# Mask rows copied by VectorE, transfers signalled by part, blanks from step 3, and edits to fillers and experts

## The edit

- The constant rows 96 to 127 of `qs` and `ks` are no longer spread by ScalarE (one image of 8 repeats) and sent by SyncE in eight transfers of 256 KB. VectorE copies each stack's rows from `kmask` and `qmask`, one pair of copies in each of the steps 0 to 3.
- The stack transfers count on one semaphore for each part, not one for each stack of the ring; who overwrites a part waits for that part's transfers alone.
- The six transfers that blank the slots (877.5 KB each) go out in steps 3 to 8, not 1 to 6; the first weight loads and the first slot stores move back by two steps, and stores get eight semaphores.
- The 32 filling products of step 1, slot 4 become 5, the 8 of step 2, slot 6 become 4.
- The turning of the first group's maxima goes ahead of the `S` unit of its slot.
- Experts: `b2t` has a semaphore of its own and is loaded after the second expert's rows; `turned(e0, 1)` goes ahead of the last two `normalise`; the last two rows' product with ones, one fp32 product before, becomes two fp32r products of a high and a low part, which VectorE makes in two more operations.

```diff
-            fixed_rows(0)
-            fixed_rows(1)
...
-                    stack_rows(0, qp, qs[g.slot], Q_ROWS, d_q[g.slot])
+                    stack_rows(0, qp, qs[g.slot], Q_ROWS, d_q)     # .then_inc(done[part], 16)
...
-                if i == 1:
+                if i == BLANKS_AT:                                 # 3
                     sp.wait_ge(v_blank, 2)
...
-            STORES = {i: (i - 6,) for i in range(8, NG + 4)}
-            STORES[7], STORES[NG + 4] = (0, 1), (NG - 1,)
+            STORES = {i: (i - 6,) for i in range(12, NG + 4)}
+            STORES[9], STORES[10], STORES[11], STORES[NG + 4] = (0, 1), (2, 3), (4, 5), (NG - 1,)
...
                 def first_part(...):
-                    wait(act, stacked[before.slot], before.round(16 * TERMS, 16 * TERMS))
+                    wait(act, stacked[0], g.times(16 * len(rows[0])))
                 def second_part(...):
+                    wait(act, stacked[1], g.times(16 * len(rows[1])))
...
-            FILL = {(1, 1): 6, (1, 4): 32, (2, 6): 8, ...
+            FILL = {(1, 1): 6, (1, 4): 5, (2, 6): 4, ...
...
+                    if i == 2 and s == 4:
+                        turn_maxima(n, i, group(n, 0))
                     g, u = shift_unit(n, i, s, S_LAG)
...
+                def fixed_rows(ring):
+                    for stack, mask, made in ((ks[ring], kmask, p_kmask), (qs[ring], qmask, p_qmask)):
+                        dve.wait_ge(made, len(Q_MASK) + 2)
+                        dve.tensor_copy(stack[KS_ROWS:, :, :].rearrange("p h t -> p (h t)").rearrange(
+                                            "p (a t) -> p a t", t=S),
+                                        mask[KS_ROWS:, :].unsqueeze(1).to_broadcast([P - KS_ROWS, H * GB, S])
+                                        ).then_inc(v_fixed, 1)
...
                 if i < 2:
                     stats1(nxt)
+                if i == 0:
+                    fixed_rows(0)
                 maxima(0)
...
                 if i < 2:
                     norm1(nxt)
+                if 1 <= i < RING:
+                    fixed_rows(i)
                 maxima(3)
...
             load_extra(first, d_first[TURNS - 1])
             load_rows(expert(0, 1))
+            load_b2(first)
...
-                        wait(pe, v_acc, e.times(FC, FC))
-                        pe.matmul(bank[0:XR, 0:D], ones[:, :], acc[:, :], start=True, stop=True)...
+                        wait(pe, v_acch, e.times(1, 1))
+                        pe.matmul(bank[0:XR, 0:D], ones[:, :], acch[:, :], start=True, stop=False)
+                        wait(pe, v_accl, e.times(1, 1))
+                        pe.matmul(bank[0:XR, 0:D], ones[:, :], accl[:, :], start=False, stop=True)...
...
-                    dve.wait_ge(d_first[j // 2], 48 if j // 2 == TURNS - 1 else 16)
+                    dve.wait_ge(d_first[j // 2], 32 if j // 2 == TURNS - 1 else 16)
...
             turned(e0, 0)
+            turned(e0, 1)
             normalise(e0, 4)
             normalise(e0, 5)
-            turned(e0, 1)
             turned(e0, 2)
```

More of the change, by code:

```diff
@@ L35 @@
 RING = 4
+HOMES = 8
 UNITS = 8
@@ L123, in lm_block @@
         d_raw = [sem(f"d_raw{q}") for q in range(2)]
-        d_rows, d_slot, v_pos = sem("d_rows"), [sem(f"d_slot{i}") for i in range(RING)], sem("v_pos")
+        d_rows, d_slot, v_pos = sem("d_rows"), [sem(f"d_slot{i}") for i in range(HOMES)], sem("v_pos")
         def load_w1(eng, e, q, k):
@@ L182, in attention_phase @@
     BLANKS = 6
+    BLANKS_AT = 3
     SPREAD = E * SL // 96 // BLANKS
-    MASKS = 8
     Q_ROWS = ((0, 3, 2), (1, 5), (4,))
@@ L192, in attention_phase @@
         h = sb("h", [P, NB, ROW], F32)
-        pos = [sb(f"pos{i}", [P, GB], U32) for i in range(RING)]
+        pos = [sb(f"pos{i}", [P, GB], U32) for i in range(HOMES)]
         trib, constb = v["trib"], v["constb"]
@@ L238, in attention_phase @@
         osb = [sb(f"os{i}", [P, QUADS, S], F32) for i in range(GB)]
-        kmask8, qmask8 = (t[KS_ROWS:, :, :].rearrange("p a b -> p (a b)").bitcast(BF16) for t in osb)
         rec = sb("rec", [P, GB, H], F32)
@@ L260, in attention_phase @@
         d_g = [sem(f"d_g{i}") for i in range(RING)]
-        d_q = [sem(f"d_q{i}") for i in range(RING)]
-        d_k = [sem(f"d_k{i}") for i in range(RING)]
+        d_q = [sem(f"d_q_part{a}") for a in range(PARTS)]
+        d_k = [sem(f"d_k_part{a}") for a in range(PARTS)]
         d_sh = [sem(f"d_sh{i}") for i in range(RING)]
@@ L266, in attention_phase @@
         g_set, g_cst, v_cst = sem("g_set"), sem("g_cst"), sem("v_cst")
-        p_qmask, p_kmask, a_mask = sem("p_qmask"), sem("p_kmask"), sem("a_mask")
-        d_zero, d_fixed = ([sem(f"{n}{i}") for i in range(RING)] for n in ("d_zero", "d_fixed"))
+        p_qmask, p_kmask, v_fixed = sem("p_qmask"), sem("p_kmask"), sem("v_fixed")
+        d_zero = [sem(f"d_zero{i}") for i in range(RING)]
         v_xf, pe_id, v_idt, pe_w, a_wh, v_wl = (sem(n) for n in ("v_xf", "pe_id", "v_idt", "pe_w", "a_wh", "v_wl"))
@@ L333, in stack_rows @@
                     sp.dma_start(stacked[r:KS_ROWS:TERMS, :, :].rearrange("d (j c) t -> d j (c t)", c=KC),
[L334 to L343, removed]
-            fixed_rows(0)
-            fixed_rows(1)
+                                 parts[:, part].rearrange("p c t -> p (c t)")).then_inc(done[part], 16)
             def step(n, i):
@@ L355, in step @@
                     wait(sp, a_q1, g.times(1, 1))
-                    stack_rows(0, qp, qs[g.slot], Q_ROWS, d_q[g.slot])
+                    stack_rows(0, qp, qs[g.slot], Q_ROWS, d_q)
                     wait(sp, a_q2, g.times(1, 1))
-                    stack_rows(1, qp, qs[g.slot], Q_ROWS, d_q[g.slot])
+                    stack_rows(1, qp, qs[g.slot], Q_ROWS, d_q)
                     wait(sp, a_k1, g.times(1, 1))
-                    stack_rows(0, kp, ks[g.slot], K_ROWS, d_k[g.slot])
+                    stack_rows(0, kp, ks[g.slot], K_ROWS, d_k)
                     wait(sp, p_q3, g.times(1, 1))
-                    stack_rows(2, qp, qs[g.slot], Q_ROWS, d_q[g.slot])
+                    stack_rows(2, qp, qs[g.slot], Q_ROWS, d_q)
                     wait(sp, a_k2, g.times(1, 1))
-                    stack_rows(1, kp, ks[g.slot], K_ROWS, d_k[g.slot])
+                    stack_rows(1, kp, ks[g.slot], K_ROWS, d_k)
                     wait(sp, p_k3, g.times(1, 1))
-                    stack_rows(2, kp, ks[g.slot], K_ROWS, d_k[g.slot])
-                if 1 <= i < RING - 1:
-                    fixed_rows(i + 1)
-                if i == 1:
+                    stack_rows(2, kp, ks[g.slot], K_ROWS, d_k)
+                if i == BLANKS_AT:
                     sp.wait_ge(v_blank, 2)
                 for c in range(BLANKS):
-                    if i == c + 1:
+                    if i == BLANKS_AT + c:
                         sp.dma_start(slots[:, :].rearrange("(p a m) c -> p a (m c)", p=96, a=BLANKS)[:, c], blank
                                      ).then_inc(d_init, 16)
-                if i == BLANKS + 1:
+                if i == BLANKS_AT + BLANKS:
                     sp.wait_ge(d_init, 16 * BLANKS)
-                if BLANKS < i <= BLANKS + 4 * KC:
-                    e, quarter = divmod(i - BLANKS - 1, 2 * KC)
+                if 0 <= i - BLANKS_AT - BLANKS < 4 * KC:
+                    e, quarter = divmod(i - BLANKS_AT - BLANKS, 2 * KC)
                     load_half[quarter // KC](sp, e, e, quarter % KC)
@@ L409, in store_slots @@
                 pool.indirect_dma_start(out=slots[:, :],
-                                        out_offset=bass.IndirectOffsetOnAxis(ap=pos[g.slot][:, b:b + 1], axis=0),
+                                        out_offset=bass.IndirectOffsetOnAxis(ap=pos[g.off % HOMES][:, b:b + 1], axis=0),
                                         in_=h[:, GB * g.off + b, :], in_offset=None,
-                                        bounds_check=E * SL - 1, oob_is_err=False).then_inc(d_slot[g.slot], 16)
+                                        bounds_check=E * SL - 1, oob_is_err=False
+                                        ).then_inc(d_slot[g.off % HOMES], 16)
             def factors(g):
@@ L479, in step @@
                         wait(pool, a_q2, g.times(1, 1))
+                        wait(pool, d_q[2], g.times(16 * len(Q_ROWS[2])))
                         pool.tensor_tensor(qp[:, 2], qr[:, :, :], qp[:, 1], ALU.subtract).then_inc(p_q3, 1)
@@ L482, in step @@
                         wait(pool, a_k2, g.times(1, 1))
+                        wait(pool, d_k[2], g.times(16 * len(K_ROWS[2])))
                         pool.tensor_tensor(kp[:, 2], kr[:, :, :], kp[:, 1], ALU.subtract).then_inc(p_k3, 1)
@@ L486, in step @@
                         factors(g)
-                        if i < 2:
-                            gather(gathers.pop(0))
+                    if s == (0, 4)[i] if i < 2 else False:
+                        gather(gathers.pop(0))
                     if s == 7 and i == NG + 3:
@@ L513, in scalar @@
```

(77 more changed lines are left out.)

2 lines of the change are left out of this document (1 added, 1 removed).

## The program it belongs to

```python
h = table[x]
h = h + attention(layernorm(h))          # causal softmax over 128 tokens, 16 heads
xf = layernorm(h).reshape(4096, 256)
scores = softmax(xf @ wg)
top1 = argmax(scores)                    # one expert of 8 for each token
slot = top1 * capacity + rank            # rank within the expert; over capacity: dropped
y = gelu(eb @ W1 + b1) @ W2 + b2         # eb: rows of xf by slot
h = h + y[slot] * scores[top1]
```

## Where the time went without the edit

| | |
|---|---|
| time, median of 3 runs | 584.21 us (582.18 to 585.08) |
| profiled execution: time, span | 583.3 us, 581.6 us |
| PE busy | 542.6 us (93%) |
| DVE busy | 445.0 us (77%) |
| ACT busy | 329.3 us (57%) |
| POOL busy | 260.1 us (45%) |
| DMA | 74.94 MB, mean 129 GB/s |
| chain that ended last | PE 76%, DVE 9%, DMA 5%, issue 4% |

### One profiled run, no edit

The page is one execution under the profiler, slowest core; times in us unless marked ns, Lnnn a source line. Parts: engine busy times, 40 slices in busy tenths (PEclk is TensorE's granted clock), DMA queues, the critical chain, the costliest instruction groups (busy, mean ns, idle before and its releaser), DMA issues.

```text
span 581.6 us, 14307 instructions
## 1 busy us (share of the span) xinstructions
PE 542.6 (93%) x5179; PEld 463.7 (80%) x5179; DVE 445.0 (77%) x1196; ACT 329.3 (57%) x728; POOL 260.1 (45%) x346
## 2 busy tenths in 40 slices
PE   6987999999999999998888899999999999999991
PEld 3766777777878888776544899999999999999991
DVE  7355689999999999988565495959696887969550
ACT  3334666666766666664624674838392929375620
POOL 6645877777666767775552012030304030212121
PEclk9998999999999999998899899999999999999997
DMA  3889877665656656651123204233343324130000
GB/s 112 180 211 268 248 208 202 181 193 171 179 158 180 170 172 170 179 167 38 40 84 106 104 9 152 87 132 105 108 128 101 136 95 141 50 116 23 15 21 13
DMA packets 55349, 74.94 MB, mean 129 GB/s; under 512 B 8243, under 2 KB 47402, under 8 KB 54704
## 3 DMA queue, kind: packets, MB, share of 16 engines
q1 hardware_dynamic: 49264, 61.24, 36.4%
q0 software_dynamic: 5248, 12.66, 6.9%
q10 hardware_dynamic: 768, 0.13, 0.1%
HBM read 28.47 MB, written 19.10 MB: 82 GB/s over the span
## 4 chain that ended last, share of the span: by engine, by line
PE 76%; DVE 9%; DMA 5%; issue 4%; ACT 2%; POOL 2%; POOLq 0%; SPq 0%; ACTq 0%
PE M L685 13%; PE PV L1294 12%; PE S L1275 10%; PE C L1275 10%; PE M L1294 8%; PE PV L829 5%; PE C L721 5%; PE S L737 3%; PE M L627 3%; DMA qs<-nm 3%; DVE mx L915 2%; PE PV L634 2%; PE M L1240 2%; PE M L706 2%; DMA b2t<-in_L_ffn_b_dram 1%
## 5 line engine op out<-in xcount | busy, mean ns | idle before, releaser
L1167 POOL DMA_INDIRECT out_dram<-ys,xs x40 | 39.6, 991 | 211.4 <-DVE ys L1347 196.4
L531 ACT ACTIVATE pt<-C 128x512 f32<-128x512 f32 x128 | 76.2, 595 | 54.0 <-PE C L721 43.1
L473 POOL TENSOR_SCALAR_AFFINE_SELECT pt<-pt 128x512 f32<-128x512 f32 x128 | 81.3, 642 | 35.3 <-ACT pt L531 34.2
L1375 DVE TENSOR_TENSOR hl<-gl,hh 128x258 fp32r<-128x258 f32 (+1 forms) x128 | 62.7, 492 | 35.7 <-ACT hh L1208 32.3
L915 DVE TENSOR_REDUCE mx<-S 128x4 f32<-128x512 f32 x128 | 86.6, 681 | 4.2 <-PE S L737 4.2
L1215 ACT ACTIVATE gl<-S,biases 128x384 f32<-128x384 f32 (+1 forms) x64 | 33.9, 531 | 55.0 <-PE S L1275 54.0
L1208 ACT ACTIVATE hh<-gl 128x258 fp32r<-128x258 f32 (+1 forms) x128 | 59.2, 469 | 0.0
L829 PE MATMUL PV<-pt,va 128*32 128x128 f32 x1024 | 55.2, 289 | 2.7 <-ACT os L541 1.2
L721 PE MATMUL C<-qs,ks 97*128 97x128 bf16 x512 | 51.8, 225 | 3.7 <-DMA qs<-nm 3.7
L1294 PE MATMUL PV<-weh,hh 128*128 128x256 f32 x192 | 55.2, 287 | 0.0
L1294 PE MATMUL PV<-weh,hl 128*128 128x256 f32 x192 | 54.0, 281 | 0.0
(11 more groups left out here) (180 smaller groups left out, 1652.7 us busy)
## 6 DMA issues: line engine op xcount, KB each, us to landing
w_raw<-in_L_ffn_W_dram SPq DMA_DIRECT2D x32, 512.0 KB, 5.3
qs<-qp SPq DMA_DIRECT2D x96, 128.0 KB, 2.5
ks<-kp SPq DMA_DIRECT2D x96, 128.0 KB
rows_of_slots<-w_raw SPq DMA_DIRECT2D x6, 877.5 KB
xs<-rows_of_slots SPq DMA_DIRECT2D x7, 650.0 KB
out_dram<-h SPq DMA_DIRECT2D x16, 256.0 KB
ks<-os SPq DMA_DIRECT2D x4, 256.0 KB, 5.0
qs<-os SPq DMA_DIRECT2D x4, 256.0 KB, 5.9
```

The lines of the kernel that those rows point to most:

```text
L473: pool.affine_select(out=buf[:, :, :], in_=buf[:, :, :], compare_op=ALU.is_ge, fill=0.0, base=0, pattern=[[0, 4], [1, S]], channel_multipl ...
L531: act.activation(pt[u % 4][:, :, :], bC[u % 2][:, :].rearrange("p (j t) -> p j t", j=4), ACT.Exp, scale=SCALE).then_inc(a_exp, 1)
L1375: dve.tensor_tensor(hl[:, f, at:to], gl[u % 4][:, 0:to - at], hh[:, f, at:to].bitcast(F32), ALU.subtract).then_inc(v_hl, 1)
```

## On the chip

Run time went up by 1.0%.

The changed kernel takes 590.65 us (median of 20 runs, 588.52 to 594.05), the kernel before on the same chips 585.23 us (20 runs): a ratio of 1.0102, 95% interval 1.0082 to 1.0123. It is slower by 1%, where 579.5 us was forecast. The profiled execution has a span of 588.5 us, against 581.6 before.

A forecast was written before the change was run, and what follows sets the result against it. TensorE was taken to set the attention's pace from 75 us, so the outcome falls before 60 us and at the seam: 584.2 - 2.7 (start) - 2.5 (seam) + 0.5 (clock) = 579.5 us, range 573 to 585.

The forecast's parts named there:

- what a pair of copies costs at its place: VectorE, steps 0 to 3: 1.2 us a copy, 2.4 a pair; first fits a gap, third and fourth cost about 1.5.
- The fillers: Step 1: 27 fewer filling products take 5.8 us off the chain, of which 2.2 us are won at the maxima.
- The 0.9 us of the four products of step 2: Step 2: 4 fewer filling products, given as 0.9 us.
- its 2.7 us: The win forecast for the start of the kernel, before 60 us.
- Less filling: TensorE's clock: fewer filling products may cost 0.5 us.
- The stack transfers: Start of the kernel: ScalarE's wait of 6.53 us for them, until 30.07 us, should be nearly gone.
- The transfer of the first maxima: Start of the kernel: emptier queues may take 2 us off its 4.44 us.
- From 75 us on: Attention from 75 us: TensorE sets the pace and the change hardly touches it.
- The seam: Between the phases: TensorE waited 2.55 us for xl, behind a normalise held by b2t; new order wins 2.5 us.
- The experts: Expert phase: the cheaper product and VectorE's two added operations cancel.
- The rival for slower: Copies cost 4.5 us each, pair one delays step 0 by 6.4 us; time about 592 us; chance 12%.

## Looking back

### Why the prediction was wrong

**The main cause.** VectorE's copies of the mask rows cost about 9 us, more than all the rest of the change wins (3.4 us). With the mask rows put back on ScalarE and in transfers, and the rest of the change kept, the kernel took 581.82 us instead of 590.65; with the copies alone put into the kernel before, it went from 585.17 to 596.05 us, 10.9 us. More than half of it hangs on where they stand: with three of the four pairs made earlier, on the same engine, the kernel took 584.92 us.

**The step that failed: what a pair of copies costs at its place.** The prediction took 1.2 us a copy, which no row of before showed and which was right (1.22 us measured), and 2.4 us a pair. It let the first pair fit into a gap at no cost, had the maxima of step 1 begin near 32.2 us in spite of the second, and let the third and fourth cost 1.5 us together. The maxima began at 37.43 us. By the starts of VectorE's subtraction `kr`, one for each group, the four steps from the first group to the fifth take 64.70 us with the copies and 53.52 with the mask rows back on ScalarE, 11.2 us more: 3.1, 3.5, -0.7 and 5.3 us. At the end of the two profiled executions 9.3 us of it are left. What the prediction had left out:
- *The neighbour.* In steps 1 and 2 GpSimd's subtraction for `kp` falls on the copies. Each waits for the other: the second copy takes 2.17 us, and the pair 3.3 us. The first pair does fit into its gap for VectorE (it ends at 17.96 us, `qr` starts at 17.99), but it delays GpSimd's work, which then falls on VectorE's `xn`; that takes 3.02 us instead of 0.73.
- *The place.* In the kernel before `xn` ended at 33.97 us and the maxima began at 34.44. In the changed kernel `xn` ends at 34.05, and the pair stands between it and the maxima, for which TensorE waits. So 32.2 us needed `xn` to come about 4 us earlier, and it came no earlier. The chain of waits holds 3.3 us of copies in each of steps 1 and 2.
- *The clock.* In step 3 TensorE stood for 3.14 us until 68.72 us, worked for 1.2 us, stood for 1.19 us, and was then granted 0.50 from 70 to 75 us. That step took 20.14 us instead of 14.82: 2.9 us more idle time, and 2.4 us more for the same products. The pair itself took 2.8 us. With the fourth pair moved to an idle stretch the kernel took 587.37 us, 3.3 us less.

The third pair looks free (-0.7 us) only beside the kernel with the transfers, where the transfer of the maxima takes 5.43 us in that step. With the pairs made earlier the step takes 14.11 us instead of 17.05, so there the third costs 2.9 us. How the cost splits between place and neighbour isn't shown, as every move changed both.

**The fillers: a gain that wasn't there.** The prediction won 2.2 us from 27 fewer products. Put back into the changed kernel, they changed nothing (590.87 us against 590.65): the products ran while VectorE still copied, and what they took beyond that they gave back by the clock (0.81 us for six products against 1.43). In the kernel before, VectorE stood idle for only 0.46 us ahead of the maxima, so the removed products could give more only if VectorE's `xn` came earlier too. With the mask rows back on ScalarE and the fillers few it does, and the maxima begin at 31.37 us, 3.1 us earlier than before; behind the first pair of copies it doesn't. The 0.9 us of the four products of step 2 stand in the working and not in its 2.7 us, which is 2.2 + 2 - 1.5.

**Less filling: 0.5 us of clock forecast, more seen.** Part of the low clock comes from the copies: from 20 to 30 us it was 0.70 and 0.62 with them and 1.00 with the mask rows back on ScalarE. But with these back and the fillers still few, TensorE was granted 0.50 from 45 to 50 us, where the kernel before had 1.00, and the steps from the second `kr` to the fourth took 28.91 us against 26.52 before. No run put the fillers back there, so their share of these 2.4 us stays open.

**The stack transfers: right, but hidden by the copies.** ScalarE's wait of 6.53 us for them is gone. It now waits for TensorE's projection instead and starts at 30.21 us, 0.14 us later than before, since `xn` came late and the clock was low. With the mask rows back on ScalarE it starts at 25.79 us, and the step from the first `kr` to the second takes 9.79 us against 12.36 before; so the gain doesn't need the 2 MB of mask rows gone from the queues. The transfer of the first maxima fell from 4.44 to 3.40 us, half of what was forecast.

**From 75 us on: not quite untouched.** From the fifth `kr` to the last slot numbers the changed kernel took 2.3 us more, mostly in the three steps with two groups' stores (49.3 us against 46.9). With blanks and stores put back the three steps shortened, but the kernel didn't (591.02 us).

**The seam: right.** Forecast were 2.5 us; the stretch from the last slot numbers to the experts' first product shrank by 2.85 us, and TensorE's wait of 2.55 us for `xl` is gone. With the copies alone put into the kernel before, the order is the old one, and a wait of 1.96 us for `xl` is left. The first expert then took 1.45 us less, at a full granted clock where it had been 0.83 from 320 to 330 us. No experiment took this part alone.

**The experts: nearly right.** They were taken to cancel. From the first expert's `gx` to the last's, the changed kernel is 1.2 us shorter (214.22 us against 215.41). For the last expert the two fp32r products take 0.24 us in the chain, the fp32 one 0.52. In the other experts VectorE's two new operations, 0.31 and 0.44 us, now stand in the chain ahead of them; TensorE is all the same busy for 199.4 us of the 200 from 350 us.

**The rival for slower** (592 us, 12%) named the copies, but as copies of 4.5 us each. The time came out near it with copies of 1.22 us, by waits that the rival hadn't either. The chance of slower was too small, since the price of a copy was taken for the only doubt about them.

### What to carry to other kernels

An operation moved to an engine that is 77% busy isn't priced by its duration. Look at what waits behind it at that place, at what GpSimd does beside it in that moment, whether TensorE stands idle meanwhile, and at which clock it goes on; here 1.22 us became up to 2.17, and a pair of 2.8 us lengthened a step by 5.3. If work isn't urgent (these rows are written once), put it where the engine stands idle: with three of the four pairs moved there or nearly there the same eight copies cost 5.7 us less. And look for what stands behind the wait or the filling that is removed: 5.8 us of fillers were gone and the maxima came 3 us later, since the work just ahead of them on VectorE came no earlier and the copies stood behind it.

### What the runs showed of the hardware

- A copy of 32 partitions by 4096 bf16 elements within SBUF, its source repeated, takes VectorE 1.22 us, 0.30 ns an element, where f32 operations took 1.1 ns. The Trainium skill, VectorE: DVE Perf Modes, section "What auto-detection actually checks", says that a 16-bit operation with a single source, source and destination both in SBUF, takes the 4x mode if their outer dimensions are even or equal; by that rule the trace agrees.
- Where such a copy met an operation of GpSimd, one of the two waited: 2.17 us for both the second copy and the subtraction beside the pair, and 2.35 us for a GpSimd operation on two elements a partition that takes 0.70 alone.
- Two f32 `xn` operations of VectorE (128 partitions by 256, SBUF to SBUF) took 2.83 to 3.03 us beside GpSimd's two subtractions in the six kernels in which GpSimd had been delayed into them, and 0.72 and 0.73 us in the two in which it had not.
- After 3.14 us of idle time TensorE went on at the full clock for 1.2 us; after 1.19 us more it went on at 0.50, until past 75 us: 0.61 us for four products of `C` that take 0.40 at the full clock.
